# Packing the row maxima of short key chunks: one reduction and one set of mask products for two or four pairs of heads

## The chip, the cores and the metric

The kernel runs on one core of a Trainium2 chip. The metric is the time of one execution on the device in microseconds (us). Engines are named as in the profile: PE (TensorE, matrix products), PEld (its weight loads), DVE (VectorE), ACT (ScalarE), POOL (GpSimd) and SP (SyncE, which here only issues transfers).

## The reference

Four layers act on x of shape 2 x 1024 x 512, each on a layer norm of it, each added to it: an attention with a sigmoid in place of the softmax, a small routed feed-forward layer, a softmax attention, and the feed-forward layer again. The change concerns the softmax attention alone: 32 heads with their own queries share one key and one value of 16 channels.

```python
qkv = hidden_states @ Wqkv
q = qkv[..., :nH * d].reshape(B, S, nH, d)      # nH = 32, d = 16
k = qkv[..., nH * d:nH * d + d]
v = qkv[..., nH * d + d:]
scores = jnp.einsum('bqhd,bkd->bhqk', q, k) * scale
alibi = slopes[:, None, None] * (pos_k - pos_q).astype(jnp.float32)
scores = jnp.where(causal[None, None], scores + alibi[None], NEG_INF)
probs = jax.nn.softmax(scores, axis=-1)
attn = jnp.einsum('bhqk,bkd->bqhd', probs, v).reshape(B, S, H)
return attn @ Wo
```

## The kernel before

`plan()` writes one list of events; each engine walks that list in order and runs its own part, with semaphores between engines. A unit is an event that fills one of three PSUM slots (`pair`, two banks of 512 columns each, used in rotation): PE fills the slot, then DVE or ACT reads it, and the unit three places later may have it.

The softmax attention of a batch goes over eight query tiles `qt` of 128 rows. For the softmax it needs the largest score of each row first. A unit `max` takes one pair of heads `g` (16 pairs; the two heads lie in partitions 0 to 63 and 64 to 127 of `qs` and of the stacked keys `kst`), one query tile and one chunk `c` of up to 512 keys: two products, one for each head, each into its own bank. In a query tile's last chunk, the one with the diagonal, four small bf16 products add the causal mask (`lower` and `upper` times `after_q`). Then one `tensor_reduce` on DVE takes the largest value of each row and head. The last chunk is `w` keys wide: 128 for query tiles 0 and 4, 256 for 1 and 5, 384 for 2 and 6, 512 for 3 and 7. Tiles 4 to 7 also have a first chunk of 512 keys.

When all maxima of a tile are there, the unit `mt` transposes them on PE (L963), DVE splits them in two parts (L1208, L1210), and SP copies these into the query stack (L589, four transfers). Only then can the tile's exponentials run: PE forms keys x queries with the maximum subtracted (L973, with masks at L978 and L982 on the diagonal), ACT takes the exponential (L798), and PE multiplies with the values (`pv`, L843). `ot`, `tt` and `wo` (L989, L994, L999) transpose, normalise and multiply the finished tile with `Wo`.

The order is set by `softmax_events()`. A group is one (query tile, half of the heads, key tile); there are 72 in a batch, and tile `qt` begins with group `qt * (qt + 1)`. In a group stand two exponential units, one `pv` of two groups earlier, and maxima of later tiles. To place the maxima, the function goes backwards from the last tile: tile `qt` must have its `mt` `LEAD` = 4 groups ahead of its first exponential, and each group takes up to `MAX_RATE` = 3 maxima; what finds no place goes into `first`, a list that runs ahead of group 0.

SP also moves the stacks of queries (L556, L564), one for each two tiles; the third stack's transfers follow the `mt` of tile 1 and the fourth's that of tile 4 (`THIRD_BEHIND`, `MOVE_BEHIND`).

Of the kernel before, what the change touches and what calls it, by code (L numbers as in the profile page):

```python
# [10 lines left out]
ALU = mybir.AluOpType  # L11
ACT = mybir.ActivationFunctionType
AX = mybir.AxisListType

B, T, D = 2, 1024, 512
P = 128
NT = T // P
KT = D // P
CH = 512
NC = T // CH  # L20
TPC = CH // P
HA = 4
HB, DH = 32, 16
HP = P // 2
HEADS = (slice(0, HP), slice(HP, P))
G = HB // 2
# [12 lines left out]
NQS = 3  # L39
# [181 lines left out]
    return units, events  # L221


def softmax_events():

    groups = [(qt, half, kt) for qt in range(NT) for half in range(2) for kt in range(qt + 1)]  # L230
    extra = [[] for _ in groups]
    at, room_left = len(groups), 0
    first = []
    for qt in reversed(range(NT)):
        start = qt * (qt + 1) - LEAD
        if at > start:
            at, room_left = start, MAX_RATE
        us = [("mt", qt)] + [("max", qt, c, g) for c in reversed(range(qt // TPC + 1)) for g in reversed(range(G))]
        for u in us:
            if room_left == 0:  # L240
                at, room_left = at - 1, MAX_RATE
            (extra[at] if at >= 0 else first).insert(0, ("unit",) + u)
            if u[0] == "max":
                room_left -= 1
    ev = []
    waiting = []
    for n, (qt, half, kt) in enumerate(groups):
        ahead = extra[n]
        waiting.append((qt, half, kt))
        exps = [("unit", "exp", qt, half, kt, gp) for gp in range(2)]  # L250
        for what in GROUP_ORDER:
            if what == "exp":
                ev.append(exps.pop(0))
            elif what == "max" and ahead:
                ev.append(ahead.pop(0))
            elif what == "pv" and len(waiting) > LAG:
                q2, h2, k2 = waiting.pop(0)
                ev.append(("pv", q2, h2, k2))
                ev += after(q2, h2, k2)
        ev += ahead  # L260
    for q2, h2, k2 in waiting:
        ev.append(("pv", q2, h2, k2))
        ev += after(q2, h2, k2)

    return first, put_off(ev)
# [24 lines left out]
def build(nc, x_in, bv_q, bv_k, bv_v, wqkv_in, wo_in, w_in, bias_in, gate_in, ics_in, ocs_in, cq_in, ramp_in, out):  # L290
    units, events = plan()

    with ExitStack() as ctx:
# [26 lines left out]
        qs = sb("qs", [P, NQS, G, 2 * P], F32R)  # L320
# [30 lines left out]
        after_q = sb("after_q", [P, P], BF16)  # L351
# [60 lines left out]
        kst = [kst_all[:, P * a * (a + 1):P * (a + 1) * (a + 2)] for a in range(NT // 2)]  # L412

        lower, upper = place[:, HP:HP + P], place[:, 0:P]
# [34 lines left out]
        dve_took = sem("dve_took")  # L449
# [41 lines left out]
        unit_of = {(u["kind"],) + u["args"]: u for u in units}  # L491
# [20 lines left out]
            return (2 * b + f) * NT + t  # L512

        def last_max(b, qt):
            return unit_of["max", b, qt, qt // TPC, G - 1]

        first_max = {}
        for u in units:
# [283 lines left out]
        def _(eng):  # L802
# [9 lines left out]
            for h in range(HA):  # L812
                mm = eng.matmul(aux[1][:, h * P:(h + 1) * P], sel[:, h, :], bnd[:, 2, :], start=True, stop=True)
# [34 lines left out]
            for e in events:  # L848
# [6 lines left out]
                u = e[1]  # L855
                kind, args, bank = u["kind"], u["args"], pair[u["slot"]]
                b = args[0]
# [81 lines left out]
                elif kind == "max":  # L939

                    _, qt, c, g = args
                    w = min(CH, (qt + 1) * P - c * CH)
                    diag = c == qt // TPC
                    if u is first_max[b, qt]:
                        eng.wait_ge(mask_ready, 6)
                        eng.wait_ge(kst_ready, b * NT // 2 + qt // 2 + 1)
                        eng.wait_ge(stack_moved[qt // 2], 16 * 28 * (b + 1))
                    for i, mine in enumerate(HEADS):
                        mm = eng.matmul(bank[:, i, 0:w], qs[mine, qt // 2 % NQS, g, qt % 2 * P:(qt % 2 + 1) * P],  # L949
                                        kst[qt // 2][mine, c * CH:c * CH + w], start=True, stop=not diag)  # L950
                    if diag:
                        for i, mine in enumerate(HEADS):
                            eng.matmul(bank[:, i, w - P:w], lower[mine, :], after_q[mine, :], start=False, stop=False)  # L953
                        for i, mine in enumerate(HEADS):
                            mm = eng.matmul(bank[:, i, w - HP:w], upper[mine, :], after_q[mine, 0:HP],  # L955
                                            start=False, stop=True)
                elif kind == "mt":
                    _, qt = args
                    if qt < TPC:
# [45 lines left out]
        def _(eng):  # L1005
# [96 lines left out]
            for e in events:  # L1102
# [86 lines left out]
                                          kst[-1][r:r + DH, cols].bitcast(F32), ALU.subtract).then_inc(keys_step, 1)  # L1189
                elif kind == "max":  # L1190
                    _, qt, c, g = args
                    w = min(CH, (qt + 1) * P - c * CH)
                    o = mx[:, qt % 2, c, :] if qt >= TPC else nmx[:, qt % 2, :]
                    if 2 <= qt < TPC and g == 0:
                        eng.wait_ge(filled, unit_of["mt", b, qt - 2]["k"] + 1)
                    o = o.rearrange("p (j g) -> p j g", j=2)[:, :, g]
                    eng.tensor_reduce(o, bank[:, :, 0:w], AX.X, ALU.max, negate=True).then_inc(dve_took, 1)  # L1197
                    if c == qt // TPC and g == G - 1 and qt >= TPC:

                        eng.wait_ge(*took_at(u))  # L1200
                        eng.wait_ge(filled, unit_of["mt", b, qt - 2]["k"] + 1)
                        eng.tensor_tensor(nmx[:, qt % 2, :], mx[:, qt % 2, 0, :], mx[:, qt % 2, 1, :], ALU.min
                                          ).then_inc(max_ready, 1)
# [68 lines left out]
```

## Time and profile before

| | us |
|---|---|
| median of 3 runs | 1136.51 (1132.03 to 1139.67) |
| profiled execution, its own time | 1142.31 |
| span of the profiled execution, first to last instruction | 1140.6 |
| PE busy | 978.0 (86%) |
| DVE busy | 632.3 (55%) |
| ACT busy | 455.1 (40%) |
| POOL busy | 122.1 (11%) |

Times in the rows below count from the start of the span. A line number is that of the kernel before. PEld overlaps PE, and matrix products overlap one another, so that a start is better to read than a duration. The granted clock is given as a share of 2.4 GHz. In the timelines, neighbouring instructions of one kind are merged: `x16` are sixteen of them, and the time ahead of the engine's name runs from the first's start to the last's end.

### The profile page before, as it was taken

The page shows a single profiled execution, that of the slowest core. Times are in us where ns is not written, and L with a number is a line of the kernel's source. Part 1 is how long each engine was busy: PE and PEld are TensorE (multiplying, and loading weights), DVE is VectorE, ACT ScalarE, POOL GpSimd, SP SyncE. Part 2 cuts the span into 40 slices and gives each one's busy share as a digit, 9 for nine tenths or more (in the row PEclk, how much of TensorE's full clock was granted, in tenths as well). Part 3 has the DMA queues.
Part 4 walks back from the last instruction along what each step waited for, and adds up shares of the span by engine and source line. Part 5 has one row for each costly group of instructions (what it writes and reads, how often), then busy time and mean ns, then how long its engine had stood idle before and what let it go on. Part 6 is the DMA issues. An engine that isn't in the chain of part 4 may idle for free.

```text
span 1140.6 us, 14705 instructions
## 1 busy us (share of the span) xinstructions
PE 978.0 (86%) x5951; PEld 521.9 (46%) x5951; DVE 632.3 (55%) x965; ACT 455.1 (40%) x548; POOL 122.1 (11%) x165
## 2 busy tenths in 40 slices
PE   3899988898888989898868998899998888989975
PEld 2676744643433333433645674545433333334433
DVE  5523534887485768533344253539874776683323
ACT  2334122034555565556423422210545564656631
POOL 4421201100000000200504102010000000001020
PEclk9889879678999989888887896885899999988886
DMA  8000016140040000002020000442200300000100
GB/s 228 1 1 1 1 22 103 29 73 2 1 72 6 1 2 1 3 6 69 1 74 1 1 1 1 72 77 43 37 1 15 62 2 1 2 3 1 37 1 37
DMA packets 36732, 31.05 MB, mean 27 GB/s; under 512 B 9765, under 2 KB 31281, under 8 KB 36602
## 3 DMA queue, kind: packets, MB, share of 16 engines
q1 hardware_dynamic: 30464, 25.71, 11.9%
q10 hardware_dynamic: 6202, 4.42, 1.5%
q8 instruction: 47, 0.77, 0.3%
q14 instruction: 19, 0.16, 0.0%
HBM read 8.61 MB, written 4.19 MB: 11 GB/s over the span
## 4 chain that ended last, share of the span: by engine, by line
PE 62%; DVE 12%; issue 11%; ACT 10%; POOL 2%; DMA 1%; ACTq 1%; DVEq 0%; POOLq 0%
PE aux L843 12%; PE pair L973 9%; ACT pb L798 8%; PE pair L949 6%; PE pair L888 6%; PE pair L999 6%; PE pair L919 5%; PE aux L829 4%; PE pair L927 3%; DVE xn L1077 2%; DVE nmx L1197 2%; PE pair L897 2%; DVE st L1108 2%; PE pair L989 1%; DVE mx L1197 1%
## 5 line engine op out<-in xcount | busy, mean ns | idle before, releaser
L798 ACT ACTIVATE pb<-pair 128x1024 f32<-128x1024 f32 x288 | 288.9, 1024 | 282.5 <-PE pair L973 161.0
L1197 DVE TENSOR_REDUCE mx<-pair 128x2 f32<-128x1024 f32 (+3 forms) x256 | 249.5, 1020 | 63.3 <-PE pair L955 37.4
L949 PE MATMUL pair<-kst_all,qs 64*128 64x512 f32 (+3 forms) x768 | 178.8, 471 | 11.6 <-DVE nmx L1197 3.8
L973 PE MATMUL pair<-qs,kst_all 64*128 64x512 f32 x576 | 141.6, 506 | 34.8 <-ACT pb L798 33.0
L843 PE MATMUL aux<-pb,vb 128*32 128x512 f32 x1152 | 164.3, 644 | 0.0
L973 PEld LDWEIGHTS pair<-qs,kst_all 64*128 64x128 f32 x576 | 54.8, 195 | 143.0 <-ACT pb L798 69.4
L949 PEld LDWEIGHTS pair<-kst_all,qs 64*128 64x128 f32 x768 | 83.5, 214 | 53.6 <-DVE mx L1197 19.0
L1197 DVE TENSOR_REDUCE nmx<-pair 128x2 f32<-128x256 f32 (+3 forms) x128 | 97.6, 818 | 8.0 <-PE pair L955 6.9
L637 POOL TENSOR_TENSOR rstd<-ve,neghalf 128x4 f32<-128x4 f32 x16 | 16.2, 1014 | 801.5 <-DVE ve L1070 801.5
L888 PE MATMUL pair<-work,xnT 128*128 128x512 f32 (+1 forms) x192 | 79.3, 562 | 3.7 <-DVE work L1116 3.5
L927 PE MATMUL pair<-xnT,wqkv 128*128 128x512 f32 x128 | 71.4, 722 | 4.9 <-ACT xnT L739 4.9
L829 PE MATMUL aux<-work 128*128 128x128 f32 x576 | 69.5, 282 | 4.9 <-issue 4.9
L919 PE MATMUL pair<-wT,h_split 128*128 128x512 f32 x256 | 72.7, 430 | 0.0
L879 PE MATMUL pair<-ident,xn 128*128 128x128 f32 x256 | 42.3, 322 | 34.7 <-DVE xn L1077 34.7
L829 PEld LDWEIGHTS aux<-work 128*128 128x128 f32 x576 | 68.1, 198 | 6.4 <-issue 6.2
L953 PE MATMUL pair<-after_q,place 64*128 64x128 bf16 x512 | 68.1, 263 | 0.0
L999 PE MATMUL pair<-wo,xnT 128*128 128x512 f32 x128 | 63.7, 644 | 1.8 <-ACT xnT L786 1.8
L1077 DVE TENSOR_SCALAR xn<-x,mv,rstd 128x512 f32<-128x512 f32 x64 | 51.8, 871 | 19.0 <-POOL rstd L637 19.0
L739 ACT ACTIVATE xnT<-pair 128x1024 f32<-128x1024 f32 x28 | 28.1, 1024 | 77.4 <-PE pair L879 77.4
L919 PEld LDWEIGHTS pair<-wT,h_split 128*128 128x128 f32 x256 | 49.0, 201 | 17.5 <-issue 8.4
L888 PEld LDWEIGHTS pair<-work,xnT 128*128 128x128 f32 x192 | 39.5, 216 | 37.8 <-issue 30.1
L955 PE MATMUL pair<-after_q,place 64*128 64x64 bf16 x512 | 55.5, 213 | 0.0
(142 smaller groups left out, 942.4 us busy)
## 6 DMA issues: line engine op xcount, KB each, us to landing
qs<-qT_hi SPq DMA_DIRECT2D x128, 64.0 KB, 2.4
x<-in_L_attn_a_x_dram SPq DMA_DIRECT2D x8, 512.0 KB, 3.7
qs<-narrow SPq DMA_DIRECT2D x32, 128.0 KB, 4.7
out_dram<-x SPq DMA_DIRECT2D x8, 512.0 KB, 2.9
qs<-q_early SPq DMA_DIRECT2D x32, 64.0 KB, 2.4
qs<-h_split SPq DMA_DIRECT2D x32, 64.0 KB, 2.4
signs<-in_L_ffn_weight_dram ACTq DMA_DIRECT2D x1, 1024.0 KB, 7.3
wqkv<-in_L_attn_b_Wqkv_dram ACTq DMA_DIRECT2D x8, 128.0 KB, 5.2
```

The costliest lines, as they stand in the source:

```text
L798: eng.activation(pb[:, n % NPB, :, :], bank[:, :, :], ACT.Exp).then_inc(act_took, 1)
L829: mm = eng.matmul(aux[n % 2][:, lo:lo + P], aw[m % 2][:, i, lo:lo + P], va[:, i, h * P:(h + 1) * P], start=(i == 0), stop=(i == t))
L843: mm = eng.matmul(aux[half][j * QR:(j + 1) * QR, :], vb[:, kt, :], pb[:, exp_index[u["k"]] % NPB, i, :], start=(kt == 0), stop=(kt == qt), ...
L888: mm = eng.matmul(bank[:, i - i0, w:CH], xnT[:, h, i * P:(i + 1) * P], qT[:, h, c * CH + w:(c + 1) * CH], start=True, stop=True)
L919: mm = eng.matmul(bank[:, 0, :], h[:, kt, t % TPC * P:(t % TPC + 1) * P], wT[:, kt, :], start=(m == 0), stop=(m == len(parts) - 1))
L927: mm = eng.matmul(bank[:, 0, :], wqkv[:, kt, k * P:(k + 1) * P], xnT[:, kt, c * CH:(c + 1) * CH], start=(kt == 0), stop=(kt == KT - 1))
L949: mm = eng.matmul(bank[:, i, 0:w], qs[mine, qt // 2 % NQS, g, qt % 2 * P:(qt % 2 + 1) * P], kst[qt // 2][mine, c * CH:c * CH + w], start=T ...
L953: eng.matmul(bank[:, i, w - P:w], lower[mine, :], after_q[mine, :], start=False, stop=False)
L973: mm = eng.matmul(bank[:, i, :], kst[qt // 2][mine, kt * P:(kt + 1) * P], qs[mine, qt // 2 % NQS, g:g + GQ, qt % 2 * P:(qt % 2 + 1) * P], ...
L999: mm = eng.matmul(bank[:, 0, :], attT[:, kt * P:(kt + 1) * P], wo[:, kt, :], start=(kt == 0), stop=(kt == KT - 1))
L1077: eng.tensor_scalar(xn[:, t, :], x[:, t, :], mv[:, t, 0:1], rstd[:, t:t + 1], ALU.subtract, ALU.mult).then_inc(xn_ready, 1)
L1197: eng.tensor_reduce(o, bank[:, :, 0:w], AX.X, ALU.max, negate=True).then_inc(dve_took, 1)
```

## The change

`packed(qt, c)` says how many pairs of heads fit into the 512 columns of a bank: four for a chunk of 128 keys, two for 256, one otherwise. A `max` unit then stands for that many pairs. The planner makes one unit for each packed set and counts it as one in `MAX_RATE`, so that the places of the maxima in the list move too. PE runs the same products of queries and keys as before, side by side in the bank, then one set of four mask products over the whole set, in which the mask is broadcast along the pairs. DVE runs one reduction over the whole slot, which gives two maxima for each pair.

```diff
+def width(qt, c):
+    return min(CH, (qt + 1) * P - c * CH)
+
+def packed(qt, c):
+    return CH // width(qt, c) if CH % width(qt, c) == 0 else 1
...
-        us = [("mt", qt)] + [("max", qt, c, g) for c in reversed(range(qt // TPC + 1)) for g in reversed(range(G))]
+        us = [("mt", qt)] + [("max", qt, c, g) for c in reversed(range(qt // TPC + 1))
+                             for g in reversed(range(0, G, packed(qt, c)))]
...
-            return unit_of["max", b, qt, qt // TPC, G - 1]
+            return unit_of["max", b, qt, qt // TPC, G - packed(qt, qt // TPC)]
...
-                    for i, mine in enumerate(HEADS):
-                        mm = eng.matmul(bank[:, i, 0:w], qs[mine, qt // 2 % NQS, g, qt % 2 * P:(qt % 2 + 1) * P],
-                                        kst[qt // 2][mine, c * CH:c * CH + w], start=True, stop=not diag)
+                    n = packed(qt, c)
+                    for a in range(n):
+                        for i, mine in enumerate(HEADS):
+                            mm = eng.matmul(bank[:, i, a * w:(a + 1) * w],
+                                            qs[mine, qt // 2 % NQS, g + a, qt % 2 * P:(qt % 2 + 1) * P],
+                                            kst[qt // 2][mine, c * CH:c * CH + w], start=(a == 0),
+                                            stop=not diag and a == n - 1, skip_group_check=n > 1)
                     if diag:
+                        last = [bank[:, i, 0:n * w].rearrange("p (a w) -> p a w", a=n) for i in range(2)]
                         for i, mine in enumerate(HEADS):
-                            eng.matmul(bank[:, i, w - P:w], lower[mine, :], after_q[mine, :], start=False, stop=False)
+                            eng.matmul(last[i][:, :, w - P:w], lower[mine, :],
+                                       after_q[mine, :].unsqueeze(1).to_broadcast([HP, n, P]), start=False, stop=False,
+                                       skip_group_check=n > 1)
                         for i, mine in enumerate(HEADS):
-                            mm = eng.matmul(bank[:, i, w - HP:w], upper[mine, :], after_q[mine, 0:HP],
-                                            start=False, stop=True)
+                            mm = eng.matmul(last[i][:, :, w - HP:w], upper[mine, :],
+                                            after_q[mine, 0:HP].unsqueeze(1).to_broadcast([HP, n, HP]),
+                                            start=False, stop=True, skip_group_check=n > 1)
...
-                    o = o.rearrange("p (j g) -> p j g", j=2)[:, :, g]
-                    eng.tensor_reduce(o, bank[:, :, 0:w], AX.X, ALU.max, negate=True).then_inc(dve_took, 1)
-                    if c == qt // TPC and g == G - 1 and qt >= TPC:
+                    n = packed(qt, c)
+                    o = o.rearrange("p (j g) -> p j g", j=2)[:, :, g:g + n]
+                    eng.tensor_reduce(o, bank[:, :, 0:n * w].rearrange("p j (a w) -> p j a w", a=n), AX.X, ALU.max,
+                                      negate=True).then_inc(dve_took, 1)
+                    if u is last_max(b, qt) and qt >= TPC:
```

## Rows read from the trace of the kernel before

**Rows 1.** The page, busy us of the engines, their shares of the span.

```profile
PE 978.0 (86%) x5951; PEld 521.9 (46%) x5951; DVE 632.3 (55%) x965; ACT 455.1 (40%) x548; POOL 122.1 (11%) x165
```

**Rows 2.** Windows: us; busy us of PE, PEld, DVE, ACT, POOL; clock; DMA.

```profile
202.00:222.00 20.00, 16.72 (x197) 13.74 (x194) 18.79 (x39) 0.22 (x1) 4.11 (x2) 0.59 0.15 24
222.00:245.00 23.00, 22.43 (x154) 11.78 (x154) 20.02 (x26) 4.12 (x5) 0.00 (x0) 0.53 0.51 80
...
287.00:314.00 27.00, 23.20 (x210) 11.10 (x211) 11.42 (x25) 13.95 (x15) 0.00 (x0) 0.95 0.00 1
```

**Rows 3.** Timeline of VectorE before the first exponentials: start us, us, instructions.

```profile
204.53 6.68 DVE L1197 TENSOR_REDUCE nmx<-pair 128x2 f32<-128x256 f32 x16
...
212.47 9.66 DVE L1197 TENSOR_REDUCE nmx<-pair 128x2 f32<-128x512 f32 x16
...
223.49 13.06 DVE L1197 TENSOR_REDUCE nmx<-pair 128x2 f32<-128x768 f32 x15 [0.21 <-PE pair L955]
```

**Rows 4.** Timeline of TensorE, first exponentials of tile 0 (half clock) and of tile 2.

```profile
234.87 0.80 PE L973 MATMUL pair<-qs,kst_all 64*128 64x512 f32 x2
235.47 0.44 PE L978 MATMUL pair<-before_k,place 64*128 64x256 bf16 x2
...
263.24 0.42 PE L973 MATMUL pair<-qs,kst_all 64*128 64x512 f32 x2
...
264.07 1.93 PE L843 MATMUL aux<-pb,vb 128*32 128x512 f32 x8
```

**Rows 5.** Timeline of TensorE, a group with three 128-key units.

```profile
298.38 0.50 PE L973 MATMUL pair<-qs,kst_all 64*128 64x512 f32 x2
...
301.61 0.50 PE L973 MATMUL pair<-qs,kst_all 64*128 64x512 f32 x2
```

**Rows 6.** Timeline of TensorE, a group with three full-width units.

```profile
446.53 0.49 PE L973 MATMUL pair<-qs,kst_all 64*128 64x512 f32 x2 [0.37 <-ACT pb L798]
...
450.25 0.49 PE L973 MATMUL pair<-qs,kst_all 64*128 64x512 f32 x2 [0.32 <-ACT pb L798]
```

**Rows 7.** Timeline of TensorE, a group without maxima.

```profile
969.76 0.73 PE L973 MATMUL pair<-qs,kst_all 64*128 64x512 f32 x4
...
971.46 0.73 PE L973 MATMUL pair<-qs,kst_all 64*128 64x512 f32 x4
```

**Rows 8.** Timeline of VectorE, three full-width maxima on end.

```profile
449.51 3.49 DVE L1197 TENSOR_REDUCE mx<-pair 128x2 f32<-128x1024 f32 x3 [0.23 <-PE pair L955]
```

**Rows 9.** Groups by form, VectorE's maxima: count, then busy us, mean ns.

```profile
L1197 DVE TENSOR_REDUCE nmx<-pair 128x2 f32<-128x1024 f32 x32 | 37.5, 1220 | 5.9 <-PE pair L955 5.8
...
L1197 DVE TENSOR_REDUCE nmx<-pair 128x2 f32<-128x256 f32 x32 | 12.8, 422 | 0.8
```

**Rows 10.** Timeline of TensorE, one 256-key unit at half clock.

```profile
213.36 0.56 PE L949 MATMUL pair<-kst_all,qs 64*128 64x256 f32 x2
213.72 0.33 PE L953 MATMUL pair<-after_q,place 64*128 64x128 bf16 x2
```

**Rows 11.** Groups by form, TensorE's mask products: count, then busy us, mean ns.

```profile
L953 PE MATMUL pair<-after_q,place 64*128 64x128 bf16 x512 | 68.1, 263 | 0.0
...
L982 PE MATMUL pair<-before_k,place 64*128 64x512 bf16 x128 | 26.8, 415 | 0.0
...
L978 PE MATMUL pair<-before_k,place 64*128 64x256 bf16 x128 | 19.5, 301 | 0.0
```

**Rows 12.** Timeline of TensorE, group 16 with its output product.

```profile
313.28 3.86 PE L999 MATMUL pair<-wo,xnT 128*128 128x512 f32 x8
317.07 0.50 PE L973 MATMUL pair<-qs,kst_all 64*128 64x512 f32 x2
...
319.02 0.40 PE L973 MATMUL pair<-qs,kst_all 64*128 64x512 f32 x2
```

**Rows 13.** Timeline of SyncE's queue, the third query tile's maxima.

```profile
247.16 0.59 SPq L589 DMA_DIRECT2D qs<-mT_hi  x1
```

**Rows 14.** DMA issues: count, KB each, median us to landing.

```profile
qs<-mT_lo SPq DMA_DIRECT2D x32, 8.0 KB, 1.9
```

More of the change, by code:

```diff
@@ L941, in _ @@
                     _, qt, c, g = args
-                    w = min(CH, (qt + 1) * P - c * CH)
+                    w = width(qt, c)
                     diag = c == qt // TPC
@@ L1191, in _ @@
                     _, qt, c, g = args
-                    w = min(CH, (qt + 1) * P - c * CH)
+                    w = width(qt, c)
                     o = mx[:, qt % 2, c, :] if qt >= TPC else nmx[:, qt % 2, :]
```

## Prediction

> **What bounds the kernel now.** The page comes first: TensorE is busy for 978.0 of 1140.6 us and VectorE for 632.3 [rows 1], but those are means over stages, and the change touches only the softmax attention, once per batch. So I cut that attention into stretches. In the first, from 202 to 245 us in batch 0, VectorE is busy 18.79 of 20 us and then 20.02 of 23, and ScalarE, which has to make the exponentials, does next to nothing (0.22 us, then 4.12) [rows 2]. The reader sees there a start-up in which only the maxima run. VectorE's timeline names it: 16 reductions of 256 elements in 6.68 us, 16 of 512 in 9.66, 15 of 768 in 13.06 [rows 3]. Batch 1 repeats the pattern. It stands bare on the path, because the first exponential's product follows only at 234.87 [rows 4].
>
> After that the work goes in 72 groups, one for each (query tile, half of the heads, key tile): two exponential slots, a product with the values, and up to three maxima that fill TensorE's and VectorE's time. I read the price of a group from the starts of equal exponential products in successive groups: 3.23 us with three maxima over 128 keys [rows 5], 3.72 with three over the full 512 [rows 6], 1.70 with none [rows 7]. Three full reductions back to back take 3.49 [rows 8], so a full group runs at VectorE's pace. The 128-key group doesn't (its reductions take 3 x 0.42 [rows 9]): it is held by the ring of three slots, in which each product waits until the slot's last reader is through.
>
> **What the change does to the order.** The planner works backwards and allows three maximum units in a group, whatever they hold. Query tiles 0 and 4 need 4 units in place of 16 for their last chunk, tiles 1 and 5 need 8. Counting backwards from group 52 by the planner's rule, I get per batch 47 units ahead of group 0 before and 19 after (4 of tile 0, 8 of tile 1, 7 of tile 2), and 81 in groups 0 to 26 before, 69 after. Groups 3 and 10 keep one and two units, 9, 17 and 18 none; eight units of tile 2 move into groups 0 to 2. From group 27 on nothing changes.
>
> **Term 1, the start-up.** VectorE: a full-width reduction costs 1.22 us alone [rows 9] and 3.49 / 3 = 1.16 in a train [rows 8]. A packed reduction reads as many elements but writes 4 or 8 results; no row has that. Its bounds are 1.16 from below and, from above, the parts that it replaces: 4 x 0.42 = 1.67 for four [rows 9], 2 x 9.66 / 16 = 1.21 for two [rows 3]. I take 1.16, since the rows grow with elements read. Tile 0: 4 x 1.16 = 4.65, so it ends at 209.2 instead of 211.2. TensorE fills the first three slots while VectorE is still on the keys. The fourth, at half clock (0.59 granted in this stretch [rows 2]), takes at most 4 x 0.36 for the pairs of products, by the wider 256-key pair [rows 10], and 0.30 + 0.42 for the masks, by products with the same columns [rows 11]: 2.16. It starts when the first slot comes free at 205.7 and is there at 207.9; VectorE wants it at 208.0. Then come the transpose and the next tile's first slot, 1.26 us now (212.47 - 211.21 [rows 3]); the fuller slot takes some 0.5 longer, as one more pair of 0.36 and more mask columns must run ahead of the reduction. Tile 1 thus starts at 210.95, and 8 x 1.16 = 9.3 brings it to 220.25, 1.9 earlier than 222.13. Of tile 2, eight units of 13.06 / 15 = 0.87 leave the start-up: 7.0. Together 8.9; I use 8.8 per batch.
>
> **Term 2, groups 0 to 26.** The emptied groups give back at most 3.72 - 1.70 = 2.0 each [rows 6, 7]. Group 17 carries nothing else: 2.0. 18 and 9 also carry the transposes of an earlier tile, whose time stays: I estimate 1.9 and 1.7. Group 3 loses two of three units, 1.2 by the same two prices; group 10, which holds an output product of 3.86 us [rows 12] that hides most of its maxima, loses one: 0.3. Sum 7.1. In groups 0 to 2, units over 384 keys stand where units over 512 stood, which is 1.16 - 0.87 = 0.3 each for VectorE; not all of it is on the path: I estimate 1.0 for the nine. Against that, groups 11 to 15 get full-width units where 128-key units stood, at most 3.72 - 3.23 = 0.5 each; those that hold a transpose anyway less: 1.3. Group 16 gets three slots of four pairs. At full clock such a slot takes TensorE half of the 2.16 above, about 1.0, of which one 128-key unit is a quarter, 0.25. Now, 1.95 us pass from its second exponential to the next group's first (317.07 to 319.02 [rows 12]); after, two packed slots are filled and reduced there and the transposed maxima wait for the last: 0.3 + 2 x 1.0 + 1.2 + 0.8 = 4.3. With 0.75 for the first slot that is +3.1. Groups 22 to 26 go from 256-key units to full or packed ones: I estimate +2.2, of which 1.3 is the wait for the last packed reduction in 26. The transposed maxima of tiles 2 and 3 move to the end of groups 2 and 8, behind two more reductions: 0.5 each. Sum of what is added 7.5; the stretch gives 8.1 - 7.5 = 0.6 per batch. Its bounds are wide: 4 us worse if the emptied groups give back half, 4.4 better if the additions hide behind the output products and transposes.
>
> TensorE's mask products fall by 160 of each of the two kinds, but the columns stay the same, and a pair of 64- or 128-column products was already overlapped with its neighbours; I put it at nothing. The cover is VectorE's 1.16 per slot in the start-up. Without it, the 4 x 0.36 + 0.72 at half clock would show: 1.0 per slot of four.
>
> **What is late next.** SyncE issues the third stack of queries right after tile 1's maxima, and only then tile 2's: its first of four transfers goes at 247.16 [rows 13], the last some 1.9 later, and lands 1.9 after that [rows 14], at 251; the exponentials that need it start at 263.24 [rows 4]. SyncE moves up by 1.9 us with tile 1, the exponentials by some 10. About 3 us are left; a larger gain at that point would be cut off there.
>
> **The sum.** 2 x (8.8 + 0.6) = 18.8 us off the profiled execution's 1142.31 (span 1140.6): 1123.5. That execution lies 0.5% above the median of the runs, 1136.51; on the median it is 1117.7, and I say 1118. By the bounds of term 2 alone it is 1109 to 1127.
>
> **Rivals.** *The moved work comes back.* If every group of the stretch ran at VectorE's pace, its maxima would count by their length: before 48 x 1.16 + 16 x 0.60 + 16 x 0.42 + 0.87 = 72.9, after 9 x 0.87 + 60 x 1.16 = 77.4, a loss of 4.5 per batch. Then 2 x 4.3 remain: 1128. For it speaks that full groups do run at that pace [rows 6, 8]; against it, that 128-key groups take 3.23 with only 1.27 of reductions. Chance 0.11.
>
> *The packed reduction costs as much as its parts* (1.67 and 1.21). The start-up then gains 6.4 instead of 8.8, and in the groups four slots of four at 0.5 more and eight of two at 0.05 more turn the 0.6 won into 1.8 lost: 2 x 4.6 = 9.2, so 1127. Chance 0.07.
>
> *The masks' strided output.* The packed masks write 64 or 128 columns out of each 128 or 256. Rows: the exponentials' mask already writes 64 of each 128 in a 256-column product, and takes 301 ns, between 263 for 128 columns and 415 for 512, both contiguous [rows 11]; so I charge nothing. Doubled, 40 such pairs per batch at 0.30 would add up to 12 us: 1142, no change. The Trainium skill, page "PSUM — Partial Sum Buffer", section "Specifications (TRN2)", says that access patterns that aren't contiguous slow matmuls significantly, and would have it so; the 301 ns speaks against it for runs of 64. Chance 0.03.
>
> *The clock*, which ends on the other side. TensorE is granted 0.59 and 0.53 in the start-up, although it is busy 16.72 of 20 and 22.43 of 23 us there [rows 2]: half speed, 1.2 GHz, for most of it. If packed slots and empty groups keep the clock low further into the groups, a group pays about 1.9 - 1.0 for the values (1.93 at half clock [rows 4]) and some 0.3 more, as the pair of an exponential takes 0.60 then [rows 4]: 1.2 to 1.3. Some 15 more slow groups of 144 eat the gain, 24 make the kernel slower by 1%; with 30 it is 1155. Against it: 287 to 314 us, full of 128-key units, has 0.95 [rows 2]. Chance 0.05.
>
> **How the numbers follow.** The forecast has 0.72, what is left over 0.02. Within 1% (1125.1 to 1147.9, about what a measurement of this kernel can tell from no change) fall the first and third rival, most of the second and a tail of the forecast: 0.23. Faster by more than 1%: 0.70. Slower: 0.07. The range takes in the forecast's bounds, the first two rivals and a little for tile-to-tile error: 1108 to 1131.
>
> **What would show it.** VectorE's timeline at the start-up: 4 reductions near 4.7 us, 8 near 9.3, 7 near 6.1, and the first exponential's product some 8.8 us earlier after the first reduction. Groups 17 and 18 near 2 us, group 16 near 10. Packed reductions near 1.2 us. The forecast is wrong if these reductions read 1.6, if group 27 starts no earlier after group 0 by more than the rivals allow, if TensorE waits for tile 2's transfers, or if the granted clock of the groups lies well below 0.95.

## The result and the profile after

The changed kernel takes 1119.37 us (median of 4, 1113.76 to 1123.57) against 1134.27 us beside it: a ratio of 0.9849 with a 95% interval of 0.9805 to 0.9894, so 1.1% to 2.0% faster. The forecast was 1118. Four executions were slower than the others of their kernel (1691.91, 3556.33 and 1112.05 us in three of the experiments, 1177.42 us of the kernel before): they are in no ratio below, though the medians count them.

The two profiles of record can't be compared by their spans (1140.6 and 1117.4 us): TensorE was granted at most 0.95 in the first and 1.00 in the second. So the kernel before was profiled once more (the first experiment), and stages are compared with that profile.

The page of the changed kernel, busy time of the engines, against [rows 1]:

```profile
PE 945.7 (85%) x5631; PEld 503.0 (45%) x5631; DVE 623.0 (56%) x885; ACT 454.6 (41%) x548; POOL 122.1 (11%) x165
```

320 matrix products and 80 reductions are gone, but of VectorE's 632 us only 9. VectorE's timeline before the first exponentials, against [rows 3], and TensorE's first exponentials' product, against [rows 4]:

```profile
205.07 4.62 DVE L1217 TENSOR_REDUCE nmx<-pair 128x8 f32<-128x1024 f32 x4
...
211.32 9.14 DVE L1217 TENSOR_REDUCE nmx<-pair 128x4 f32<-128x1024 f32 x8 [0.49 <-PE pair L973]
...
221.82 6.15 DVE L1217 TENSOR_REDUCE nmx<-pair 128x2 f32<-128x768 f32 x7 [0.22 <-PE pair L973]
```

```profile
226.30 0.80 PE L992 MATMUL pair<-qs,kst_all 64*128 64x512 f32 x2
```

From the first reduction to that product 21.23 us pass, before 30.34 (234.87 - 204.53): 9.1 less. The groups by form give the new instructions their price (busy us, mean ns), against [rows 9, 11]:

```profile
L1217 DVE TENSOR_REDUCE mx<-pair 128x4 f32<-128x1024 f32 x16 | 18.7, 1218 | 2.4 <-PE pair L973 2.4
...
L1217 DVE TENSOR_REDUCE mx<-pair 128x8 f32<-128x1024 f32 x8 | 9.5, 1220 | 1.0 <-PE pair L973 1.0
...
L969 PE MATMUL pair<-after_q,place 64*128 64x512 bf16 x32 | 6.3, 387 | 0.0
...
L973 PE MATMUL pair<-after_q,place 64*128 64x256 bf16 x32 | 4.4, 269 | 0.0
```

A packed reduction costs what one of 1024 elements costs, whether it writes 2, 4 or 8 results. The mask that writes 64 of each 128 columns takes 269 ns, in line with its 256 columns: contiguous masks took 242 ns for 128 columns in this kernel and 387 ns for 512.

TensorE's row for the transposed maxima (L963, now L982) shows what is lost again. The third number is its idle time ahead of them; the first row is of the kernel before, the second of the changed one:

```profile
L963 PE MATMUL pair<-ident,nmx 128*32 128x128 f32 x16 | 5.0, 312 | 16.9 <-DVE nmx L1202 10.6 <-DVE nmx L1197 6.3
```

```profile
L982 PE MATMUL pair<-ident,nmx 128*32 128x128 f32 x16 | 4.8, 301 | 34.1 <-DVE nmx L1217 17.7 <-DVE nmx L1223 16.4
```

TensorE now waits 34.1 us in place of 16.9 for the last maxima of a tile. The 17.2 us more are as much as the whole gain, though idle time of an engine need not all be lost. Group 16, on TensorE, against [rows 12], shows one such wait:

```profile
303.88 0.49 PE L992 MATMUL pair<-qs,kst_all 64*128 64x512 f32 x2
304.21 0.56 PE L962 MATMUL pair<-kst_all,qs 64*128 64x128 f32 x8
304.61 0.39 PE L969 MATMUL pair<-after_q,place 64*128 64x512 bf16 x2
304.83 0.27 PE L973 MATMUL pair<-after_q,place 64*128 64x256 bf16 x2
304.86 0.64 PE L962 MATMUL pair<-kst_all,qs 64*128 64x128 f32 x8
...
307.88 0.27 PE L982 MATMUL pair<-ident,nmx 128*32 128x128 f32 x1 [2.03 <-DVE nmx L1223]
308.07 0.50 PE L992 MATMUL pair<-qs,kst_all 64*128 64x512 f32 x2
```

Two packed slots follow each other within 0.65 us, then TensorE stands for 2.03 us until VectorE has reduced both and taken the smaller of the two chunks' values (L1223). The clock can fall behind such a wait. The next group, 17, holds no maxima; its windows in batch 0 and batch 1 (us; busy us of PE, PEld, DVE, ACT, POOL; granted clock; DMA):

```profile
308.62:311.93 3.31, 3.31 (x16) 0.74 (x18) 0.15 (x1) 2.55 (x4) 0.00 (x0) 0.52 0.04 9
856.80:859.22 2.42, 2.42 (x20) 0.49 (x18) 0.15 (x1) 2.42 (x4) 0.00 (x0) 1.00 0.03 7
```

The same group takes 0.9 us longer at half clock. The same wait stood ahead of it in both batches, so the clock falls only in some cases.

### The profile page after: what moved, and what is told of

It is laid out like the page before. It is cut to its first block, busy times and chain, and to the rows that moved or that the text cites. A ratio compares the mean times of both kernels' runs of the same rounds, so it can differ in the third digit from the quotient of the medians.

```text
span 1117.4 us, 13985 instructions
## 1 busy us (share of the span) xinstructions
PE 945.7 (85%) x5631; PEld 503.0 (45%) x5631; DVE 623.0 (56%) x885; ACT 454.6 (41%) x548; POOL 122.1 (11%) x165
## 4 chain that ended last, share of the span: by engine, by line
PE 61%; DVE 13%; issue 12%; ACT 9%; POOL 2%; ACTq 1%; DMA 1%; DVEq 0%; POOLq 0%
PE aux L853 12%; PE pair L992 9%; ACT pb L808 6%; PE pair L898 5%; PE pair L1018 5%; PE pair L929 5%; PE aux L839 4%; PE pair L962 4%; DVE nmx L1217 3%; PE pair L937 3%; PE pair L907 2%; DVE xn L1096 2%; DVE st L1127 2%; DVE mx L1217 2%; PE pair L1008 2%
## 5 line engine op out<-in xcount | busy, mean ns | idle before, releaser
L808 ACT ACTIVATE pb<-pair 128x1024 f32<-128x1024 f32 x288 | 288.1, 1024 | 261.0 <-PE pair L992 162.9
L1217 DVE TENSOR_REDUCE mx<-pair 128x2 f32<-128x1024 f32 (+3 forms) x216 | 244.2, 1180 | 47.5 <-PE pair L962 36.4
L962 PE MATMUL pair<-kst_all,qs 64*128 64x512 f32 (+3 forms) x768 | 150.5, 430 | 11.0 <-DVE nmx L1217 5.2
L1217 DVE TENSOR_REDUCE nmx<-pair 128x2 f32<-128x768 f32 (+3 forms) x88 | 93.7, 1122 | 11.9 <-PE pair L973 11.5
L962 PEld LDWEIGHTS pair<-kst_all,qs 64*128 64x128 f32 x768 | 71.6, 198 | 52.5 <-DVE mx L1217 20.2
L898 PE MATMUL pair<-work,xnT 128*128 128x512 f32 (+1 forms) x192 | 76.6, 545 | 3.7 <-DVE work L1135 3.4
L937 PE MATMUL pair<-xnT,wqkv 128*128 128x512 f32 x128 | 68.7, 698 | 4.9 <-ACT xnT L749 4.9
L1018 PE MATMUL pair<-wo,xnT 128*128 128x512 f32 x128 | 59.1, 605 | 1.8 <-ACT xnT L796 1.8
L749 ACT ACTIVATE xnT<-pair 128x1024 f32<-128x1024 f32 x28 | 28.3, 1024 | 77.3 <-PE pair L889 77.3
L889 PEld LDWEIGHTS pair<-ident,xn 128*128 128x128 f32 x256 | 36.3, 172 | 44.3 <-issue 29.1
L969 PE MATMUL pair<-after_q,place 64*128 64x128 bf16 (+2 forms) x352 | 48.2, 269 | 0.0
```

The lines of the kernel that those rows point to most:

```text
L808: eng.activation(pb[:, n % NPB, :, :], bank[:, :, :], ACT.Exp).then_inc(act_took, 1)
L889: mm = eng.transpose(bank[:, kt // 2, at:at + P], xn[:, t, kt * P:(kt + 1) * P], ident[:, :])
L898: mm = eng.matmul(bank[:, i - i0, w:CH], xnT[:, h, i * P:(i + 1) * P], qT[:, h, c * CH + w:(c + 1) * CH], start=True, stop=True)
L937: mm = eng.matmul(bank[:, 0, :], wqkv[:, kt, k * P:(k + 1) * P], xnT[:, kt, c * CH:(c + 1) * CH], start=(kt == 0), stop=(kt == KT - 1))
L962: mm = eng.matmul(bank[:, i, a * w:(a + 1) * w], qs[mine, qt // 2 % NQS, g + a, qt % 2 * P:(qt % 2 + 1) * P], kst[qt // 2][mine, c * CH:c ...
L1018: mm = eng.matmul(bank[:, 0, :], attT[:, kt * P:(kt + 1) * P], wo[:, kt, :], start=(kt == 0), stop=(kt == KT - 1))
```

## The experiments

All stages below are read from windows cut at VectorE's first reduction, at ScalarE's first exponential, and at the first exponential of group 27: the start-up, and groups 0 to 26. us per batch is the mean of both batches. A group's time is the distance from its first exponential on ScalarE to that of the next group. The row "packed, old places" has the runs of one measurement and the stages of a second one (a single execution of 1112.16 us).

| kernel | median us | before beside it | ratio (95%) | start-up | groups 0-26 | sum |
|---|---|---|---|---|---|---|
| before (second profile) | 1130.88 (one run) | 1132.08 | | 31.8 | 122.5 | 154.3 |
| after | 1119.37 | 1134.27 | 0.9849 (0.9805-0.9894) | 22.6 | 123.8 | 146.5 |
| packed, old places | 1117.62 | 1132.08 | 0.9854 (0.9824-0.9884) | 29.4 | 116.6 | 146.0 |
| new places, not packed | 1130.75 | 1132.08 | 0.9975 (0.9948-1.0001) | 24.9 | 130.1 | 155.1 |
| masks apart | 1120.79 | 1132.08 | 0.9893 (0.9858-0.9927) | 22.6 | 123.9 | 146.5 |
| reductions apart | 1118.83 | 1135.66 | 0.9884 (0.9836-0.9933) | 24.0 | 126.6 | 150.6 |
| late transposes | 1102.76 | 1135.66 | 0.9690 (0.9636-0.9744) | 22.6 | 116.5 | 139.1 |
| old places, late transposes | 1102.18 | 1135.66 | 0.9709 (0.9671-0.9747) | 29.6 | 112.0 | 141.6 |
| late, but not tile 7's | 1100.37 | 1133.83 | 0.9701 (0.9669-0.9734) | 22.6 | 116.5 | 139.1 |
| before, late transposes | 1121.69 | 1133.83 | 0.9908 (0.9875-0.9940) | 31.8 | 120.2 | 152.0 |
| late, in the start-up too | 1099.50 | 1133.83 | 0.9707 (0.9673-0.9742) | 20.6 | 117.9 | 138.5 |
| and third stack later | 1095.95 | 1135.66 | 0.9663 (0.9615-0.9711) | 20.6 | 116.3 | 136.9 |

My theory was that of the prediction: a shorter start-up, and a stretch of groups that stays about as it is. The rivals: the merged instructions are the gain, the new places of the maxima are, or the clock is.

**Before, once more.** No edit.

> The kernel before, unchanged, for a profile at the same base clock as that of the changed kernel (0.95 was granted at most in the first profile of before, 1.00 in that of after). If the higher clock is worth what the two profiles suggest, its span falls from 1140.6 to about 1133 us, the start-up stays near 30.3 us from the first reduction to the first exponential's product, and groups 0 to 26 stay near 124 us in both batches.

The span came out at 1129.2 us, 4 below what was expected, and groups 0 to 26 of batch 0 at 121.1, 3 below; the rest came as expected. Windows of start-up and groups, batch 0 and 1; below them those of the changed kernel:

```profile
202.88:234.46 31.58, 29.37 (x274) 20.34 (x274) 29.82 (x51) 0.00 (x1) 4.12 (x2) 0.53 0.26 41
234.46:355.57 121.11, 105.39 (x822) 46.19 (x824) 84.17 (x112) 62.21 (x68) 0.00 (x0) 0.99 0.18 29
749.97:781.89 31.92, 29.71 (x274) 20.77 (x274) 30.11 (x51) 0.00 (x0) 4.12 (x2) 0.52 0.22 34
781.89:905.82 123.93, 108.97 (x822) 47.54 (x824) 84.22 (x112) 62.22 (x67) 0.00 (x0) 0.96 0.18 28
```

```profile
205.07:227.80 22.73, 14.96 (x132) 9.22 (x128) 20.84 (x23) 0.00 (x1) 4.10 (x2) 0.75 0.12 18
227.80:351.23 123.43, 108.34 (x790) 46.53 (x792) 89.08 (x100) 61.75 (x68) 0.00 (x0) 0.97 0.21 34
750.76:773.29 22.53, 15.25 (x132) 9.86 (x128) 20.84 (x23) 0.00 (x0) 4.10 (x2) 0.69 0.10 13
773.29:897.52 124.23, 109.49 (x790) 47.16 (x792) 89.02 (x100) 61.85 (x67) 0.00 (x0) 0.96 0.21 34
```

Per batch the start-up gets 9.1 us shorter and the groups 1.3 longer: 15.6 off both batches, where the runs show 14.9 between the medians. The 1.3 is no firm figure, as one batch of the kernel before took 121.1, 123.9, 125.5 or 123.8 us there in its two profiles, with the clock granted at most 0.95 in the last two. In the start-up VectorE is busy for 20.84 of 22.73 us (before 29.82 of 31.58), so it sets the pace; TensorE, busy for 14.96 of them now, was busy nearly as long as VectorE before (29.37).

**Packing and places, each alone.** The planner of the first counts what a unit holds, the second is the kernel before with the planner's count of the changed kernel:

```diff
 # packed, old places
-            if room_left == 0:
-                at, room_left = at - 1, MAX_RATE
+            while room_left <= 0:
+                at, room_left = at - 1, room_left + MAX_RATE
...
-                room_left -= 1
+                room_left -= packed(qt, u[2])
```

```diff
 # new places, not packed (room in quarters of a unit)
...
-                at, room_left = at - 1, MAX_RATE
+                at, room_left = at - 1, 4 * MAX_RATE
...
-                room_left -= 1
+                room_left -= 4 // packed(qt, u[2])
```

> Packing alone: the planner counts a packed unit as the pairs that it holds, so the maxima keep the places that they have before; 27 units stand ahead of group 0 in place of 19. My account: tile 2 keeps 15 units in the start-up, so only tiles 0 and 1 shorten it, by 2 us per batch; groups 11 to 16 and 21 to 26 get one or two slots in place of three and lose 0.5 each, some 5 us per batch: 12 to 14 us faster than before, about 1121. Theory that the merged instructions are the gain: as after, 1119. Theory that the places are the gain: as before, 1134.

> Packing at the old places once more, for a profile (the profiled execution of the first time had TensorE at half clock from end to end and shows no stage rightly). Its runs were as fast as those of after. My account: the start-up is only some 2 us shorter than before per batch (29.7 from the first reduction to the first exponential, after 22.6), and groups 0 to 27 some 6 us shorter (116 to 117, before 122.5, after 123.8), so that both kernels come out the same. If the places were free, groups 0 to 27 would stay near 122 and the runs could not be as fast as after.

> The places alone: no packing, but the planner counts the units of a short last chunk as a quarter or a half, so that the maxima stand where those of the changed kernel stand (16, 16 and 7 units ahead of group 0, twelve of tile 4 in group 16). My account: the start-up loses 8 x 0.87 = 7 us per batch, and groups 15, 16 and 24 to 26 pay some 4 to 5 for twelve and six unpacked units in a row: 4 to 6 us faster in all, about 1129. Theory that the places are the gain: as after, 1119. Theory that the merging is: as before, 1134.

Packing alone is as fast as the whole change (0.9854 against 0.9849), and its second profile has the stages that were expected of it, 29.4 and 116.6 us. The places alone are worth nothing that can be measured (0.9948 to 1.0001). Windows of batch 1, packing alone, then places alone:

```profile
741.52:771.17 29.65, 23.77 (x180) 14.06 (x176) 27.77 (x31) 0.00 (x0) 4.10 (x2) 0.58 0.25 39
771.17:887.29 116.12, 105.28 (x742) 44.14 (x744) 82.25 (x92) 60.95 (x67) 0.00 (x0) 0.97 0.19 29
```

```profile
753.42:778.44 25.02, 22.82 (x226) 17.15 (x226) 23.18 (x43) 0.00 (x1) 4.12 (x2) 0.52 0.11 16
778.44:908.31 129.87, 114.13 (x870) 50.22 (x872) 91.12 (x120) 61.79 (x67) 0.00 (x0) 0.95 0.20 32
```

The new places take 6.8 us out of the start-up and put 7.6 into the groups, per batch. Packing takes 2.4 out of the start-up and 5.9 out of the groups. So the start-up, where the changed kernel shows its gain, is where work left; the gain itself is in the packing. The theory that the places pay falls. My 4 to 6 us for them lie at the edge of the interval, and the stages show 0.8 us lost per batch.

Both edits lengthen TensorE's wait ahead of the transposed maxima. Packing alone, then places alone (before 16.8 us in the second profile, both together 34.1):

```profile
L982 PE MATMUL pair<-ident,nmx 128*32 128x128 f32 x16 | 5.0, 312 | 23.9 <-DVE nmx L1217 12.9 <-DVE nmx L1223 11.0
```

```profile
L968 PE MATMUL pair<-ident,nmx 128*32 128x128 f32 x16 | 5.1, 320 | 23.9 <-DVE nmx L1207 12.8 <-DVE nmx L1202 11.0
```

Each adds some 7 us by itself.

**Masks apart.** One set of mask products for each pair again:

```diff
+                        for a in range(n):
+                            for i, mine in enumerate(HEADS):
+                                eng.matmul(bank[:, i, (a + 1) * w - P:(a + 1) * w], lower[mine, :], after_q[mine, :], ...)
+                            for i, mine in enumerate(HEADS):
+                                mm = eng.matmul(bank[:, i, (a + 1) * w - HP:(a + 1) * w], upper[mine, :], ...)
```

> The changed kernel with one set of four mask products for each pair again (same columns, 160 more of each kind); slots, places and reductions stay packed. My prediction put the merged masks at nothing: within 3 us of after, 1119. Rival, that they are a good part of the gain: slower by 5 to 10 us. A third reading concerns the clock, which stayed near full in the start-up of after and at half in that of before: if the long mask products keep it, the granted clock of the start-up falls back to 0.5 to 0.6 here, with 0 to 4 us lost, since VectorE sets the pace there.

Both stages are as in the changed kernel to 0.1 us (22.6, 123.9), so the merged masks are worth nothing there. The ratios (0.9893, 0.9849) differ by less than their intervals and alone would not exclude the rival's 5 us; the spans of the two profiles (1117.7 and 1117.4 us) speak against it. The reading by the clock falls too: 0.60 and 0.69 were granted in the two start-ups, 0.75 and 0.69 in the changed kernel's (not near full, as I had written), but 0.69 and 0.60 in those of the kernel with late transposes below, whose masks are merged; and the length is the same in all.

**Reductions apart.** One reduction for each pair, in packed slots:

```diff
+                    for a in range(n):
+                        red = eng.tensor_reduce(o[:, :, g + a], bank[:, :, a * w:(a + 1) * w], AX.X, ALU.max, negate=True)
+                    red.then_inc(dve_took, 1)
```

> The changed kernel with one reduction for each pair (four of 256 or two of 512 elements in a slot), all else as in after. My account: VectorE sets the pace of the start-up, so it pays there what separate reductions cost back to back, 0.34 to 0.42 each against 1.16 for four: up to 2 us per batch, and some 2 to 3 in groups 15, 16 and 24 to 26: 4 to 10 us slower than after, 1123 to 1129. Rival, that the gain is fewer slots and semaphores and not the merged reduction: as after within 3 us. Rival, that it is all the reduction: near before, 1132.

By stages it is 1.4 and 2.8 us per batch longer than the changed kernel, 8.3 in all. The runs don't settle it: the median of 1118.83 lies below the expected range, and the ratios (0.9884 against 0.9849) differ by 4 us with intervals that overlap. In the start-up the 1.4 stand where they were expected, on VectorE, for tiles 0 and 1:

```profile
203.04 5.39 DVE L1218 TENSOR_REDUCE nmx<-pair 128x2 f32<-128x256 f32 x16
...
210.03 9.66 DVE L1218 TENSOR_REDUCE nmx<-pair 128x2 f32<-128x512 f32 x16 [0.50 <-PE pair L973]
```

Merged they took 4.62 and 9.14 us; in slots of their own, in the second profile of before, 6.41 and 9.66. In the groups they don't stand where expected: of groups 15, 16 and 24 to 26 only 16 grew clearly in both batches (0.4 and 0.8). Group 3 grew by 1.5 in both, though it and group 2 hold no packed slot: the clock was 0.67 there, 1.00 in the changed kernel, behind the same wait of 1.65 us in group 2. The rest stands in groups 9 and 17, also with the clock. So by the stages merged reductions are worth 1.4 us per batch in the start-up and some 0.6 in group 16; what fewer and fuller slots are worth in the groups can't be told apart from the clock.

**Late transposes.** The wait of TensorE, taken up by putting the transposed maxima behind the next group's second exponential (the second kernel joins this edit with the packing at the old places):

```diff
+            if u[0] == "mt" and at >= 0:
+                behind[at + 1].append(("unit",) + u)
+            else:
                 (extra[at] if at >= 0 else first).insert(0, ("unit",) + u)
...
                 ev.append(exps.pop(0))
+                if not exps:
+                    ev += behind[n]
```

> The changed kernel, with the transposed maxima of tiles 2 to 7 put behind the second exponential of the next group (as if the lead were some 3.5 groups). Theory from the group times of after (5.1, 6.3, 10.2 and 6.1 us in groups 2, 8, 16 and 26): TensorE stands there until VectorE has reduced the last, long slots, 1 to 2.5 us in each, and the clock falls behind it. With other products ahead of the wait, groups 2, 8, 16, 26, 38 and 52 lose 1 to 2 us each: 8 to 20 us faster than after, 1099 to 1111. Rival, that VectorE sets the pace in these groups in any case: as after, 1119. Rival, that the maxima then come too late for the exponentials: slower.

> Packing at the old places with the transposed maxima behind the next group's second exponential. If the wait is the price of the places in after, the waits here are shorter (one or two packed slots per group) and less is won: 1107 to 1115. If both gain the same, places don't matter with or without the wait.

The first takes 1102.76 us, within the expected range. Groups 2, 8, 16 and 26 of batch 1 take 3.8, 4.3, 7.7 and 3.9 us in place of 5.2, 6.7, 10.2 and 6.1, and TensorE's idle time ahead of the transposed maxima falls from 34.1 to 10.7 us; so both rivals fall. The second, 1102.18 us, lies below its range of 1107 to 1115: by the runs the old places gain about as much (0.9854 to 0.9709, against 0.9849 to 0.9690). By the stages they gain less, 4.4 us per batch against 7.4, and the sums now favour the new places by 2.5 us per batch, which the runs don't resolve. But in the first kernel group 55 grew to 8.4 and 9.3 us from 5.2. TensorE there, batch 1:

```profile
980.66 1.06 PE L895 MATMUL pair<-ident,xn 128*128 128x128 f32 x8 [2.05 <-DVE xn L1102]
...
988.57 7.00 PE L913 MATMUL pair<-gateT,xnT 128*128 128x8 f32 x32
```

It waits for the next layer's normalised rows, and the gate products run at half clock (granted 0.50; 7.00 us, 3.84 in the changed kernel).

**Not tile 7's, and the kernel before with the same edit.** `and qt < NT - 1` is added to the first condition above; the second kernel is that edit on the kernel before.

> As the kernel with the late transposed maxima, but tile 7's stay at the end of group 52. In that kernel groups 0 to 27 fell by 7 us per batch, group 52 by 2.2, but group 55 grew from 5.2 to 8.4 and 9.3, where TensorE waits for the next layer's normalised rows and then runs its gate products at half clock. If tile 7's late maxima are the reason, group 55 is back near 5.2, group 52 near 5.9, and 1 to 2 us per batch are won: 1098 to 1102. Rival, that the work before group 55 is simply done earlier and the wait for the next layer is there in any case: as before, 1102 to 1103, with group 55 still above 8.

> The kernel before, unpacked, with only the transposed maxima of tiles 2 to 6 moved behind the next group's second exponential. It tells what the packing is worth when TensorE doesn't wait for the last maxima. In before these waits stand in groups 0, 5, 16, 26 and 38, shorter ones than in after, as a 128- or 256-key reduction is short: I expect 1 to 1.6 us each in 0, 5 and 38 and little in 16 and 26, so 1124 to 1128, and the packed kernel ahead of it by 22 to 28 us. Rival, that the wait costs the same in both: 1115 to 1118.

Group 55 is back at 5.2, so tile 7's late maxima were the reason, though 1100.37 and 1102.76 are one by their intervals. Tile 4's transposed maxima now, on TensorE in group 17, to set beside group 16 above:

```profile
306.14 0.48 PE L998 MATMUL pair<-qs,kst_all 64*128 64x512 f32 x2
306.55 1.07 PE L859 MATMUL aux<-pb,vb 128*32 128x512 f32 x8
307.55 0.51 PE L998 MATMUL pair<-qs,kst_all 64*128 64x512 f32 x2
308.42 0.27 PE L988 MATMUL pair<-ident,nmx 128*32 128x128 f32 x1 [0.36 <-DVE nmx L1229]
```

The two exponential products and the values stand in front of the transpose, and the wait is 0.36 us. The kernel before gains 0.6% to 1.25% by the same edit; its 1121.69 us lie below the expected 1124 to 1128, between the forecast and the rival. Group 5 lost 1.1 us, group 38 1.7 and 2.0, and 26 lost 0.9. From there the packed kernel is 0.9701 / 0.9908 = 0.979, some 23 us ahead (21 between the medians). The whole change shows 17 us (1134.27 x 0.0151) when the wait is left in. The intervals of the two overlap; the stages have 12.9 us per batch against 7.8, so by them the whole change, packing and places, is worth more once TensorE doesn't wait.

**The start-up's two transposes, and the limit in SyncE's queue.** Tile 0's and tile 1's transposed maxima behind two units of the next tile; then the third stack behind tile 2's maxima:

```diff
+    for n in reversed([n for n, e in enumerate(first) if e[1] == "mt"]):
+        first.insert(n + 2, first.pop(n))
...
-THIRD_BEHIND = 1
+THIRD_BEHIND = 2
```

> As the first of these, and in the start-up the transposed maxima of tiles 0 and 1 each stand behind two units of the next tile, so that VectorE has work while they are transposed. In after VectorE stands idle there from 209.69 to 211.32 and from 220.46 to 221.82 us, but for 0.6 us of splitting each. If the start-up is VectorE's alone, it loses 2 to 2.4 us per batch: 4 to 5 us faster than the first of these. Rival, that two of three slots are then taken by reductions that the transpose has to wait for, so that TensorE becomes the bound: the same within 1 us.

> The last kernel (late transposed maxima, tile 7's excepted, and later ones in the start-up) with the third stack of queries moved behind tile 2's transposed maxima in place of tile 1's. In that kernel the start-up is 2.1 us shorter per batch, but group 5 grew from 4.3 to 5.8 and 5.2: TensorE waits 1.9 us for tile 2's four transfers, which stand in SyncE's queue behind the 20 us of the third stack. This is the limit that the prediction named. If it is right, group 5 is back at 4.3 and 1 to 1.5 us per batch are won: 1096 to 1098. Rival, that the third stack then comes too late for tile 4's first maxima in group 10: group 10 grows instead, and the time stays at 1100 or rises.

The first shortens the start-up by 2.1 us per batch, as VectorE's idle time foretold, and gains nothing in the runs (0.9707 against 0.9701), where 4 to 5 us were expected: groups 5 and 6 grew, and of the 2.1 us the sum of the stages keeps 0.6. TensorE's first exponentials of tile 2, in the first of these kernels:

```profile
249.41 0.50 PE L1000 MATMUL pair<-qs,kst_all 64*128 64x512 f32 x2 [1.92 <-DMA qs<-mT_lo]
```

A transfer ends last: the four of tile 2's maxima go at 244.82 to 248.01 us, behind the third stack. With the stack moved, group 5 is at 4.30 in both batches and group 10 has not grown (6.97). That kernel has the lowest median of the study, 1095.95 us, 2.9% to 3.9% faster than before; the runs don't set it apart from the four next to it, but by the stages 1.6 us per batch are won, a little more than expected. Its start-up and groups in batch 1:

```profile
734.96:755.51 20.55, 15.70 (x132) 8.89 (x128) 20.48 (x23) 0.00 (x0) 4.12 (x2) 0.70 0.03 6
755.51:871.72 116.21, 106.66 (x789) 45.94 (x791) 87.37 (x97) 61.82 (x68) 0.00 (x0) 0.99 0.24 38
```

VectorE is busy for all but 0.07 us of the start-up: it can only get shorter if VectorE gets less to do there.

## Why the prediction was right, point by point

The number was right, 1118 against 1119.37; of the two terms, the first held in every part, and the second came out small, as forecast, though its parts did not hold. That the parts offset each other was luck.

Term 1, the start-up: 8.8 predicted, 9.1 measured. Tile 0's four reductions 4.62 us (4.65), tile 1's eight 9.14 (9.3), tile 2's seven 6.15 (6.1); from tile 0's last to tile 1's first reduction 1.63 (1.76). The reduction's price, 1.16 in a train, was right, and the rival in which it costs as much as its parts is out. The half clock that I assumed for the start-up was not there in full (0.75 and 0.69 granted), and this changed nothing, because VectorE has the pace: as batch 0 of the masks-apart kernel shows, with 0.60 and the same 22.7 us. (For the masks at half clock I took 0.30 and 0.42 us from [rows 11], which are means, mostly at the higher clock; at half clock a pair with 256 columns took 0.44 [rows 4].)

The masks: nothing predicted, nothing found in the stages. The strided output: predicted free, and the 269 ns bear that out. The rule of the Trainium skill ("PSUM — Partial Sum Buffer", "Specifications (TRN2)") that such patterns slow matmuls significantly is not seen for runs of 64 fp32 columns.

Term 2, groups 0 to 26: 0.6 us per batch shorter predicted, 1.3 longer measured against the second profile, inside its bounds. (Two sums of mine are slightly off: the additions make 7.6 and not 7.5, and the upper bound of the forecast is 1126 and not 1127.) For group 16 the price held (+3.1 predicted; 10.20 against 7.07), though a packed slot fills in 0.65 us and not 1.0. Two parts were mis-sized. The emptied groups 3, 9, 10, 17 and 18 gave back 5.0 us, the mean of both batches, and not 7.1. And the wait for the transposed maxima of tile 3 added 2.3 in group 8, not 0.5, of which 1.1 came back in group 5, where that wait had been; group 2 grew by 1.0. Group 4, for which I had nothing, lost 0.9.

I also left out of this term that the clock can fall behind these waits: groups 9, 17 and 27, without maxima, took 2.98, 2.42 and 2.93 us with 1.00 granted, and 4.55, 3.31 and 4.55 with 0.50 to 0.52. That is why group 17 gave back 1.5 us in one batch and 0.7 in the other, and group 9 gave back 1.1 in one and took 0.4 more in the other.

The rival "the moved work comes back" was out as a whole, since the time fell by 1.5%, but without packing the new places did just that: they saved 6.8 us in the start-up and cost 7.6 in the groups. Its reason was another, though. Not every group ran at VectorE's pace: groups 0 to 2, which took the eight units of tile 2, stayed as long as they were (0.1 us more), and groups 8, 15, 16, 25 and 26 grew by 2.4, 1.2, 4.6, 1.7 and 2.4. I had booked 7.0 of the 8.8 us to those units. The gain was there because packed units shorten both stages wherever they stand (2.4 us of the start-up and 5.9 of the groups, per batch, at the old places), which my terms didn't single out. So the sum was right with the wrong account of its origin, and in that too it was lucky.

The limit in SyncE's queue: I gave it some 3 us of room (my own figures make 4). In the changed kernel the last of tile 2's transfers is issued at 246.30 and the exponentials that need it start at 250.57, so with 1.9 us to landing some 2 us were left, and the kernel with the shorter start-up ran into it with 1.92 us.

The clock as a rival on the slow side: groups 0 to 26 had 0.97 and 0.96, so it was out. What remains open: the runs of one kernel spread by 4 to 16 us between executions, more than most of the last steps are worth. The longer executions have the lower mean granted clock (the kernel before: 1126.70 us at 0.909, 1140.49 at 0.897), but why the grant differs is not shown.

## What to carry to other kernels

When units are merged, or more of them are put just ahead of a dependent step, whoever waits for the last of them in program order pays: here some 7 us from the merging alone, 7 from the places alone, 17.2 together, as much as the gain that was left. Move that step behind independent work in the same pass. Moving work from an exposed stage into a full one is worth only what the full stage has to spare; try the placement and the merging apart before crediting either. And when a stage gets shorter, look in the transfer queues for the next arrival: here a stack that was not yet needed stood ahead of four small transfers that were.

## What was not expected of the hardware

A reduction of 1024 elements takes 1.22 us whether it writes 2, 4 or 8 results. Eight 64-row products of 128 columns with their own weights, issued on end into one bank pair, started a mask product 0.40 us after the first (304.21 to 304.61), 0.10 per pair, against 0.16 for one pair with its masks (298.71 to 298.87, the starts of two units on end in the kernel before). And the start-up that was granted 0.53 and 0.52 before was granted 0.60 to 0.76 in the kernels whose start-up is that of the changed kernel, although TensorE was busy for 66% of that stage in the first of these (14.96 of 22.73 us) in place of 93%. Why is not shown.
